# GpSimd held while VectorE normalises, split fp32r projections, input rows loaded first, and 24 products on a block of ones

## What was changed

- A first block of GpSimd that made the constants is gone; they are made at the start of the main block, and `ident` is awaited where it is used.
- The rows of x are loaded ahead of those of ctx, Wq ahead of Wk.
- All projections of keys and queries but those of the first chunk are three fp32r products on split operands. Six operands (Wk, Wq and both pairs' ctx and normalised x) are rounded by ScalarE (`operand_high`) and subtracted by GpSimd (`operand_low`).
- GpSimd waits at the end of `layer_rstd`, `y_root` and `z_root` until VectorE has written the normalised rows.
- `queries` and `keys_values` make all products with the high part of the latents first.
- 24 fp32r products of 128 columns on a block of ones stand after `transpose_z:1`; 22 instead of 15 warm-up products stand at the start.
- The last layer's weights have buffers of their own, are loaded at group 5 and not after the last group, and are dequantised and split among the attention steps. The loads of group 1's key and query weights stand ahead of the first output weights (`next_kq`).
- The last products, residual and store go by halves of 256 columns.
- The order strings of all four engines are new; of them only the entries that name new steps are shown.

```diff
--- before.py
+++ after.py
+WHOLE_CHUNKS = 1
...
-WARM_PRODUCTS = 15
-
-
-LAG = 3
+WARM_PRODUCTS = 22
+
+
+F1_GROUP = 5
...
+    ffn_output:1 context_project:7.0 context_project:7.1 keys_values:0 transpose_z:1 on_constants:24
...
+    operand_high:0 operand_high:1 operand_high:2 operand_high:3 exp_k:0.0.0 exp_k:0.0.1 scale_value_output exp_q:0.0
...
+    k_weight, q_weight = ([f1_high_c[:, 2 * n + part, :] for part in range(2)] for n in range(2))
+    c_parts = [[flat[:, part * HIDDEN:(part + 1) * HIDDEN] for part in range(2)],
+               [f1_low_c[:, 0, :], kv_high[1][:, HIDDEN:]]]
+    x_parts = [[flat[:, (2 + part) * HIDDEN:(3 + part) * HIDDEN] for part in range(2)],
+               [f1_low_c[:, 1 + part, :] for part in range(2)]]
+    operands = [(wk_raw[:], k_weight, "wk_in", 16), (cn[0], c_parts[0], "c_in0", 16),
+                (wq_raw[:], q_weight, "wq_in", 16), (xn[0][:], x_parts[0], "xn_ready", 1),
+                (cn[1], c_parts[1], "c_in1", 16), (xn[1][:], x_parts[1], "xn_ready", 2)]
...
-    f1_loaded = [(raw_kq[0][:, 0:HIDDEN], raw_kq[0][:, HIDDEN:2 * HIDDEN]),
-                 (raw_kq[0][:, 2 * HIDDEN:], raw_kq[1][:, 0:HIDDEN]),
-                 (raw_kq[1][:, HIDDEN:2 * HIDDEN], raw_kq[1][:, 2 * HIDDEN:]),
-                 (raw_wo[0][:, 0:HIDDEN], raw_wo[0][:, HIDDEN:])]
-    f1_w = [w_kq[0][:, part, 0:HC * HIDDEN].rearrange("p (c n) -> p c n", c=HC) for part in range(2)]
-    uT = [[w_kq[0][:, part, (HC + k) * HIDDEN:(HC + k + 1) * HIDDEN] for part in range(2)] for k in range(HP)]
+
+    f1_weights = [f1_loaded[:, c, :] for c in range(HC - 1)] + [sq[:]]
+    f1_low_parts = [f1_low_c[:, c, :] for c in range(HC - 1)] + [f1_low_last[:]]
+    f1_scales = [w_in[:].rearrange("p c n -> p (c n)")[:, 0:HIDDEN], w_out[:], yn[:], yT[:]]
+    f1_w = [[f1_high_c[:, c, :] for c in range(HC)], f1_low_parts]
...
+            load_x(0)
             load_c(0)
-            load_x(0)
             for dst, src in ((wv_raw, wv_d), (wo_raw, wo_d)):
                 sp.dma_start(dst, src).then_inc(S["wvo_in"], 16)
             load_ct(0)
@@ -361,29 +368,31 @@
             for group in range(4, L1_KV):
                 load_context_weights(group)
 
+            def next_kq(group):
+                for h in range(2):
+                    sp.wait_ge(S["kq_low"], PIECES * (group - 1) + (h + 1) * PIECES // 2)
+                    load_kq(sp, S, raw_kq, w_d, group, h)
+
+            next_kq(1)
             sp.wait_ge(S["ystats_ready"], HP)
             for h in range(2):
                 load_o(sp, S, raw_wo, w_d, 0, h)
             for group in range(1, L1_KV + 1):
-                if group < L1_KV:
-                    for h in range(2):
-                        sp.wait_ge(S["kq_low"], PIECES * (group - 1) + (h + 1) * PIECES // 2)
-                        load_kq(sp, S, raw_kq, w_d, group, h)
+                if 1 < group < L1_KV:
+                    next_kq(group)
+                if group == F1_GROUP:
+                    sp.wait_ge(S["zt_done"], HP)
+                    for c in range(HC):
+                        load_f1(c)
                 if group >= 2:
                     for h in range(2):
                         sp.wait_ge(S["wo_low"], PIECES * (group - 2) + (h + 1) * PIECES // 2)
                         load_o(sp, S, raw_wo, w_d, group - 1, h)
-                        if group == L1_KV and h == 0:
-
-                            sp.wait_ge(S["kq_low"], PIECES * L1_KV)
-                            for c in range(HC - 1):
-                                load_f1(c)
-            sp.wait_ge(S["wo_low"], PIECES * (L1_KV - 1) + PIECES // 2)
-            load_f1(HC - 1)
-            for k in range(HP):
-                sp.wait_ge(S["out_ready"], k + 1)
-                sp.dma_start(out[k * P:(k + 1) * P, :], pair_of(xres, k)).then_inc(S["stored"], 16)
-            sp.wait_ge(S["stored"], 16 * HP)
+            for n, (k, half) in enumerate(((0, 0), (0, 1), (1, 0), (1, 1))):
+                sp.wait_ge(S["out_ready"], n + 1)
+                sp.dma_start(out[k * P:(k + 1) * P, columns(half)], pair_of(xres, k)[:, columns(half)]).then_inc(
...
+            def on_constants(count):
+
+                pe.wait_ge(S["k_exp"], 2 * HC * HP)
+                pe.wait_ge(S["all_ones"], 1)
+                for _ in range(count):
+                    nc.tensor.matmul(sp_[:, 0:P], ones[:], ones[:], start=True, stop=True)
+
+            def latent_products(i, out, moving):
+
+                p = AT_STEP[i][1]
+                if i < 2 * HP:
+                    pe.wait_ge(S["z_high"], p + 1)
+                for c in range(HC):
+                    for part in range(2):
+                        nc.tensor.matmul(out, latent_t[:, c, p, 0, :], moving(part, c), start=(c + part == 0), stop=False)
+                if i < 2 * HP:
+                    pe.wait_ge(S["z_split"], p + 1)
+                for c in range(HC):
+                    mm = nc.tensor.matmul(out, latent_t[:, c, p, 1, :], moving(0, c), start=False, stop=(c == HC - 1))
+                return mm
+
+            def products_by_halves(banks, stationary, j, moving, done):
+
+                for n, (s_part, m_part) in enumerate(((0, 0), (0, 1), (1, 0))):
+                    for b in range(2):
+                        mm = nc.tensor.matmul(banks[b], stationary[s_part][rows(b), j * P:(j + 1) * P],
+                                              moving[m_part][rows(b), :], start=(n == 0), stop=(n == 2))
+                        if n == 2:
+                            mm.then_inc(S[done], 1)
...
+                if p > 0 or j >= WHOLE_CHUNKS:
+                    pe.wait_ge(S["operand_low"], 2 * p + 4)
+                    products_by_halves(query_banks, x_parts[p], j, q_weight, "q_proj")
+                    return
...
+                if p > 0 or j >= WHOLE_CHUNKS:
+                    pe.wait_ge(S["operand_low"], 3 * p + 2)
+                    at_least(pe, S["k_exp"], at_pair(p, j, 1) - 1)
+                    products_by_halves(kp, k_weight, j, c_parts[p], "k_proj")
+                    return
...
-                for c in range(HC):
-                    mm = three_products(nc, kvp[:, 0:256], [latent_t[:, c, p, part, :] for part in range(2)],
-                                        [kq(group, part, W_KV + c * 256, 256) for part in range(2)],
-                                        c == 0, c == HC - 1)
+                mm = latent_products(i, kvp[:, 0:256], lambda part, c: kq(group, part, W_KV + c * 256, 256))
...
+                            mm = nc.tensor.matmul(fp[k][half][:, at], uT[k][u_part][:, c * P:(c + 1) * P],
+                                                  f1_w[part][c][:, at], start=(u_part + c + part == 0),
+                                                  stop=(u_part == 1 and c == HC - 1))
...
+            def operand_high(k):
+
+                whole, parts, ready, count = operands[k]
+                act.wait_ge(S[ready], count)
+                nc.scalar.activation(parts[0], whole, ACT.Copy).then_inc(S["operand_high"], 1)
...
+            nc.gpsimd.memset(ident[:], 0.0).then_inc(S["const_made"], 1)
+            nc.gpsimd.memset(consts[:, 0:LN_COL], -0.5)
+            nc.gpsimd.memset(consts[:, LN_COL:RMS_COL], LN_EPS)
+            nc.gpsimd.memset(consts[:, RMS_COL:MINUS_COL], L1_DH * RMS_EPS)
+            nc.gpsimd.memset(consts[:, MINUS_COL:], -1.0).then_inc(S["const_made"], 1)
+            pool.wait_ge(S["const_made"], 2)
+            nc.gpsimd.affine_select(out=ident[:], in_=ident[:], compare_op=ALU.not_equal, fill=1.0, base=0,
+                                    pattern=[[-1, P]], channel_multiplier=1).then_inc(S["const_made"], 1)
             chain = Chain(pool, S["pool_chain"])
+
+            def operand_low(k):
+
+                whole, parts, _, _ = operands[k]
+                pool.wait_ge(S["operand_high"], k + 1)
+                nc.gpsimd.tensor_tensor(parts[1], whole, plain(parts[0]), ALU.subtract).then_inc(S["operand_low"], 1)
...
+                pool.wait_ge(S["xn_ready"], p + 1)
...
             def y_root(p):
 
                 pool.wait_ge(S["ystats_ready"], p + 1)
-                at_least(pool, S["yn_ready"], p)
                 inverse_deviation(nc, chain, ymom, yr, consts).then_inc(S["yr_ready"], 1)
+                pool.wait_ge(S["yn_ready"], p + 1)
 
             def z_root(p):
 
                 pool.wait_ge(S["zstats_ready"], p + 1)
-                at_least(pool, S["zn_ready"], p)
                 inverse_deviation(nc, chain, zmom, zr, consts).then_inc(S["zr_ready"], 1)
+                pool.wait_ge(S["zn_ready"], p + 1)
...
-                link(nc.vector.scalar_tensor_tensor(pair_of(scaled, p), pair_of(obuf, p), g8[:], chain_bank[p],
-                                                    ALU.mult, ALU.mult))
-                link(nc.vector.tensor_tensor(pair_of(xres, p), pair_of(xres, p), pair_of(scaled, p), ALU.add))
```

(126 more changed lines are left out.)

191 lines of the change are left out of this document (87 added, 104 removed).

## The computation

```python
x = x + linear_attention(layernorm(x), ctx, ctx)   # 8 heads of 64; softmax of q over the head, of k over the sequence
x = x + lora_ffn(layernorm(x))                     # router over 8 heads, rank 16
# grouped attention: 32 query heads, 8 kv heads of 128, kv = concat(ctx, latents)
q, k, v = latents @ Wq, kv @ Wk, kv @ Wv
q, k = rms_norm(q) * q_norm_w, rms_norm(k) * k_norm_w
x = x + (softmax(q @ k.T / sqrt(128)) @ v) @ Wo    # latents = layernorm(x)
W = (w_q - 128) * scales                           # int32 weights, blocks of 32
x = x + layernorm(x) @ W.T
```

## Where the time went without the edit

| What | Before |
|---|---|
| median of 3 runs | 276.79 us (276.74 to 308.46) |
| span of the profiled execution, slowest of 8 cores | 273.6 us |
| all cores | 270.6 to 273.6 us |
| first load issued on SyncE | at 2.08 us |
| busy PE / DVE / ACT / POOL | 94% / 65% / 68% / 60% |
| PE waits, longest | 2.8 us for `same_batch` at the start; 1.8 us for GpSimd's `p_norm` near the end |

### One profiled run, no edit

The page is one execution under the profiler, slowest core; times in us unless marked ns, Lnnn a source line. Parts: engine busy times, 40 slices in busy tenths (PEclk is TensorE's granted clock), DMA queues, the critical chain, the costliest instruction groups (busy, mean ns, idle before and its releaser), DMA issues. The chain is left out here.

```text
span 273.6 us, 5106 instructions; the slowest of 8 cores (270.6 to 273.6 us)
## 1 busy us (share of the span) xinstructions
PE 256.5 (94%) x1716; PEld 211.8 (77%) x1716; DVE 176.7 (65%) x331; ACT 185.0 (68%) x499; POOL 163.1 (60%) x178
## 2 busy tenths in 40 slices
PE   5789999999998888889999999999999999997995
PEld 5556775489948767778988898899899898896873
DVE  0397897949455455856585756754595484977654
ACT  2068889888855448898876857686858868566320
POOL 1104745675885539898696897677914874041460
PEclk9999999999999999999999999999999999999799
DMA  3979900000000650364356353253039022385002
GB/s 94 289 234 302 338 17 1 2 0 2 0 2 2 174 212 8 119 217 158 116 162 224 88 183 115 68 204 115 1 83 291 16 77 79 94 188 178 1 2 77
DMA packets 9529, 31.02 MB, mean 113 GB/s; under 512 B 1568, under 2 KB 1824, under 8 KB 9504
## 3 DMA queue, kind: packets, MB, share of 16 engines
q1 hardware_dynamic: 9216, 30.17, 35.4%
q10 hardware_dynamic: 288, 0.52, 0.7%
HBM read 30.17 MB, written 0.52 MB: 112 GB/s over the span
## 5 line engine op out<-in xcount | busy, mean ns | idle before, releaser
L1031 POOL TENSOR_TENSOR l_wkq<-raw_kq,l_wkq 128x768 fp32r<-128x768 f32 x32 | 60.8, 1911 | 4.1 <-ACT l_wkq L878 4.1
L1056 POOL TENSOR_TENSOR p_norm<-p_exp,prec 128x512 f32<-128x512 f32 x16 | 17.4, 1090 | 20.2 <-DVE prec L1299 14.5
L1385 PE MATMUL tqp<-l_wo,oT 128*128 128x512 f32 x64 | 26.6, 416 | 0.1
L878 ACT ACTIVATE l_wkq<-raw_kq 128x768 fp32r<-128x768 f32 x32 | 26.3, 847 | 0.2
L1385 PE MATMUL op<-l_wkq,latent_t 128*128 128x512 f32 x64 | 26.1, 408 | 0.2 <-DVE qs L1284 0.2
L1387 PE MATMUL tqp<-l_wo,oT 128*128 128x512 f32 x64 | 25.8, 403 | 0.0
L1386 PE MATMUL tqp<-l_wo,oT 128*128 128x512 f32 x64 | 25.8, 403 | 0.0
L1386 PE MATMUL op<-l_wkq,latent_t 128*128 128x512 f32 x64 | 25.2, 393 | 0.0
L1387 PE MATMUL op<-l_wkq,latent_t 128*128 128x512 f32 x64 | 25.2, 393 | 0.0
L933 ACT ACTIVATE p_exp<-kp,bias 128x128 f32<-128x128 f32 x64 | 22.6, 369 | 1.7 <-DVE bias L1292 1.2
L991 POOL TENSOR_TENSOR qn<-qn,qrec 128x1024 f32<-128x1024 f32 x8 | 15.1, 1902 | 9.9 <-DVE qrec L1137 9.9
(11 more groups left out here) (253 smaller groups left out, 791.2 us busy)
## 6 DMA issues: line engine op xcount, KB each, us to landing
raw_kq<-in_l_w SPq DMA_DIRECT2D x16, 768.0 KB, 5.8
raw_kv<-in_l_w SPq DMA_DIRECT2D x8, 512.0 KB, 14.5
obuf<-in_l_w SPq DMA_DIRECT2D x8, 512.0 KB, 4.3
raw_wo<-in_l_w SPq DMA_DIRECT2D x8, 512.0 KB, 5.0
raw_kq<-in_f_wq SPq DMA_DIRECT2D x3, 256.0 KB, 9.0
raw_kq<-in_f_sc SPq DMA_DIRECT2D x3, 256.0 KB, 9.7
cn<-in_ctx SPq DMA_DIRECT2D x2, 256.0 KB, 6.8
xres<-in_x SPq DMA_DIRECT2D x2, 256.0 KB, 7.7
```

The costliest lines, as they stand in the source:

```text
L878: nc.scalar.activation(kq(group, 0, q * KQ_PIECE, KQ_PIECE), raw_piece(raw_kq, q, KQ_PIECE), ACT.Copy).then_inc(S["kq_high"], 1)
L1031: nc.gpsimd.tensor_tensor(kq(group, 1, q * KQ_PIECE, KQ_PIECE), raw_piece(raw_kq, q, KQ_PIECE), plain(kq(group, 0, q * KQ_PIECE, KQ_PIECE) ...
L1056: nc.gpsimd.tensor_tensor(pn[:], pe_[:], spread(prec[:], P), ALU.mult).then_inc(S["p_normed"], 1)
L1385: nc.tensor.matmul(out, stationary[0], moving[0], start=first, stop=False)
```

## Forecast, written ahead of the run

TensorE, busy 94% of the span, was taken to bound the kernel. Gains of 3 + 1.2 + 0.5 + 3 + 0.4 = 8.1 us took 276.8 to 268.7 us, with 264 to 273 us 8 times in 10.

## On the chip

Run time went up by 4.4%.

The changed kernel takes 287.49 us (median of 4 runs, 287.44 to 287.71) against 276.76 us before: ratio 1.0438, 95% interval 1.0387 to 1.049. It is slower by 4.4%, where 268.7 us was forecast.

The account below looks back on a forecast made before the run.

Parts of the forecast that it names:

- Projections: First stage: fourteen of sixteen chunks as three fp32r passes take 5.6 us off TensorE; half counted for added roundings, 3 us.
- Start: Kernel start: the first load, issued at 2.08 us behind the block that goes, comes earlier; 1.2 us.
- Middle: 75 to 115 us: holding GpSimd, earlier latent products and earlier loads cut TensorE's small waits; 0.5 us.
- Tail: Kernel end: last layer's weights loaded and split early, 3 us, citing 1.6 us from low clock; halved residual, 0.4 us.
- The prediction's one rival: ScalarE and VectorE pace the first stage, last-layer splitting delays TensorE: about 273 us; within 2% 0.23, slower by over 2% 0.05.

Follow-up runs that it names:

- the two kernels made for that: Changed kernel with group 1's loads and splits late: 276.46 us against 277.30, elsewhere 275.0 against 274.55; changed kernel with first query products awaiting output weights: 277.71 against 277.30.

## Review

### Why the prediction was wrong, and where it was right

The main cause of the measured outcome is TensorE's granted clock, not the work or the waits. In the profiled execution four of eight cores were granted 0.81 of the clock from 93 to 252 us, and ended at 284.8 to 285.4 us; the four that kept the clock ended at 264.6 to 269.5 us. That is about 20 us, on the path that sets the end since TensorE is busy for nearly all of attention. The same program on another chip, with all cores at full clock, took 269.89 us against 274.55 us for the kernel before, ratio 0.981.

The step that failed is one the prediction made in silence: it took every product at the duration it had before, at a clock of 1.00, and gave no rival in which the clock falls; the only place where it reckoned with a low clock was the tail, as a cost that goes. The runs showed 0.81 for 159 us in its place, which cost about 20 us. One number of the kernel before should have raised the question of what can slow a whole execution: 308.46 us beside two at 276.7. It isn't shown to be the same fall, as the clocks of that execution aren't on record, and falls of the kernel before on another chip took about 292 us.

The Trainium skill, "TensorE: Matmul & The Clock Gate", section "Seeing it yourself" in Part 1, states that a peak-current limit takes a die to 13/16 of the clock once three of its cores run dense products, and that zero operands don't trip it. The traces agree with the level (0.81).
Point by point, for the rest of the sum, on core 3 before and after, both at full clock (270.9 and 264.7 us):

- Projections, 3 us forecast of 5.6 us of TensorE work. A chunk was read as 1.1 us busy and set against three products at 0.23 us, start to start. That mixes two measures: busy time includes the time after the last start. The split chunks measure 3.9 us for four, 0.97 us each. So about 0.13 us a chunk is saved, not 0.4: 1.8 us for 14. TensorE's own gain was a third of the 5.6 us, and the halving, made for ScalarE and VectorE, brought the forecast nearer only by luck. The first query products of attention start 3.3 us earlier (91.7 and 88.4 us), 0.8 us of it from the start. With whole projections and the rest of the change, cores at full clock took 266.7 to 267.9 us, about 2 us more than with the split.
- Start, 1.2 us forecast: the first load is issued at 0.74 us and not at 2.08, but the first projection starts at 8.35 us and not at 9.1, 0.8 us earlier. It stands right behind the last of the 22 warm-up products (15 before), with no idle time of TensorE ahead of it, while its weights had landed by 7.55 us and its rows by 8.09. So what held it last was the warm-up, not the data.
- Middle, 0.5 us forecast. The lead grows from 3.3 us at the first query products to 4.0 us at the last transposes of the probabilities (250.7 and 246.7 us), so 0.7 us. But it is held by the early loads: with group 1's loads and splits late, the kernel took 275.0 us and not 269.9 us on one chip.
- Tail, 3.4 us forecast with the halved residual: from 4.0 us the lead grows to 6.2 us at the end, so 2.2 us. Core 3 had its full clock at the end before the change as well, while the slowest core had 0.83 from 250 to 260 us, so the 1.6 us that were forecast for that low clock can't show in this comparison.
- The sum at full clock was -6.2 us on this core (-4.7 us between the medians on the chip without a fall) where -8.1 us was forecast. The prediction's one rival had ScalarE and VectorE pace the first stage, and they didn't: TensorE was busy for 77.46 of the first 80 us.

What makes the clock fall is not settled. Ruled out: the 24 products on a block of ones, which start at 99.4 us, after the fall at 93 us, and without which all 5 runs still lost the clock (289.49 us); and the split projections, without which all 6 runs did (291.43 us). Shown: on the chip where those two lost it, the kernel in which group 1's loads came late and TensorE paused 7.6 us just before attention kept it in all 4 runs, and took 282.41 us: TensorE waited 7.6 us on one core and 10.0 us on the slowest, and was at half clock for several us after. Whether the pause or the later loads and splits did this wasn't separated: the two kernels made for that ran on chips where the changed kernel either kept its clock or wasn't run. The kernel before loses the clock too, on that chip in 3 of 7 executions (about 292 us), against 11 of 11 for the kernels without the products on ones and with whole projections. The change therefore seems to move it from sometimes to always there, and not on every chip; the changed kernel just as it is wasn't run on that chip.

### What to carry to other kernels

Before an 8-core kernel that keeps TensorE busy is made denser, look at the spread of its times: a run some 6% above the others (292 us beside 275 here) may be the clock at 0.81, and a change of the schedule can turn the occasional case into the usual one, as it seems to have done here. Read the mean clock of every core first, compare instruction counts per window and not busy shares, and run the unchanged candidate on the same chip as its variants. When a price is taken from a group's busy time, take its replacement from busy time too, and not from start to start.

### What the runs showed of the hardware

- The granted clock has a value of 0.81 beside full and half. Half was seen from 92 to 98 us on core 0 of the kernel with group 1's loads late. The value of 0.81 was held for about 159 us in each of three kernels (93.0 to 252.0 us in the changed one, 93.0 to 251.6 without the products on ones, 94.2 to 253.1 with whole projections), and ended while TensorE was still at work (10.00 of 10 us from 250 to 260). One program got it in all 4 runs on one chip and in none of 4 on another.
- Three chips gave the kernel before 274.8, 277.3 and 274.55 us in the median of its executions without a long fall. A difference of 1% between chips is as large as many a change.
- Each long fall shows in cores by pairs (0 and 1, 2 and 3, and so on) in every execution that had one, whichever pairs were hit: 0.896 and 0.895 in the changed kernel, 0.893 and 0.892 without the products on ones.
- A pause of TensorE costs more than itself: after 7.6 us of waiting the next window of 5 us of full work had a clock of 0.69. The 24 products on ones fill a shorter pause: from 100 to 110 us the clock was 0.81 with them and 0.71 without (both under the long fall).
